# Transposed attention weights leave PSUM in one instruction of 1024 columns instead of two of 512

**Trace summary.** The page is one execution under the profiler, slowest core; times in us unless marked ns, Lnnn a source line. Parts: engine busy times, 40 slices in busy tenths (PEclk is TensorE's granted clock), DMA queues, the critical chain, the costliest instruction groups (busy, mean ns, idle before and its releaser), DMA issues.

```text
span 2859.0 us, 71762 instructions
## 1 busy us (share of the span) xinstructions
PE 2217.9 (78%) x26079; PEld 1707.8 (60%) x26079; DVE 1791.5 (63%) x4077; ACT 1481.8 (52%) x3860; POOL 1421.2 (50%) x1373
## 2 busy tenths in 40 slices
PE   0759999999999662697668685776777559799996
PEld 0438888888888532343227443554555458799995
DVE  5537777776777527647777656887888453333355
ACT  1437778777777511006664246888888222223321
POOL 2319889888989444000160004565556217522257
PEclk9889999999999965898898787999999759999998
DMA  5441121112111244000000243122222312222223
GB/s 148 125 132 25 25 47 25 44 28 45 27 31 40 50 151 143 0 0 0 0 0 0 91 155 60 31 42 33 30 37 37 106 61 75 67 86 86 82 76 117
DMA packets 266136, 168.74 MB, mean 59 GB/s; under 512 B 100988, under 2 KB 261270, under 8 KB 265622
## 3 DMA queue, kind: packets, MB, share of 16 engines
q1 hardware_dynamic: 259734, 148.31, 20.3%
q0 software_dynamic: 6144, 16.79, 1.9%
HBM read 98.29 MB, written 66.62 MB: 58 GB/s over the span
## 4 chain that ended last, share of the span: by engine, by line
POOL 34%; PE 33%; issue 19%; DVE 7%; ACT 3%; SPq 2%; DMA 1%; DVEq 1%; POOLq 1%; ACTq 0%
POOL q_blocks L643 10%; POOL q_blocks_rel L648 8%; POOL weights L655 7%; PE psum L1752 6%; PE psum L1160 4%; PE psum L249 3%; PE psum L1764 3%; PE psum L1216 2%; POOL job_yg L1639 2%; POOL xs_dr L1630 2%; POOL xh L1647 2%; POOL ff_a L1134 2%; PE psum L761 2%; PE psum L731 2%; PE psum L720 1%
## 5 line engine op out<-in xcount | busy, mean ns | idle before, releaser
L643 POOL TENSOR_TENSOR q_blocks<-q_b,block 128x256 f16<-128x256 f16 x512 | 384.0, 772 | 181.9 <-DMA q_by_i<-q_dr 103.9
L839 ACT ACTIVATE weights_t<-psum 128x512 f16<-128x512 f32 x512 | 278.9, 594 | 236.8 <-PE psum L731 236.2
L731 PE MATMUL psum<-ident,weights 128*128 128x128 f32 x2048 | 292.7, 288 | 137.8 <-POOL weights L655 131.0
L904 DVE SCALAR_TENSOR_TENSOR weights_t<-psum,weights_t 128x512 f16<-128x512 f32 x512 | 327.9, 680 | 43.0 <-ACT weights_t L839 42.7
L731 PEld LDWEIGHTS psum<-ident,weights 128*128 128x128 f32 x2048 | 232.5, 146 | 197.4 <-DVE weights_t L904 142.4
L655 POOL TENSOR_TENSOR weights<-weights,recip 128x1024 f32<-128x1024 f32 x128 | 242.2, 1892 | 199.3 <-DVE recip L899 199.3
L648 POOL TENSOR_TENSOR q_blocks_rel<-q_by_i,block 128x512 f16<-128x512 f16 x256 | 298.9, 1168 | 0.0
L823 ACT ACTIVATE weights<-masked_scores,negmax 128x256 f32<-128x256 f32 x512 | 253.1, 502 | 21.1 <-DVE negmax L894 21.1
L881 DVE TENSOR_REDUCE negmax<-psum 128x4 f32<-128x1024 f32 x128 | 156.8, 1225 | 161.4 <-PE psum L720 161.4
L823 ACT ACTIVATE weights<-psum,negmax 128x256 f32<-128x256 f32 x512 | 235.9, 488 | 10.8 <-DVE negmax L881 10.8
L1647 POOL TENSOR_TENSOR xh<-xh,xh 128x512 f16<-128x512 f32 (+1 forms) x142 | 128.4, 914 | 206.6 <-ACT xh L1814 205.3
(11 more groups left out here) (282 smaller groups left out, 4451.8 us busy)
## 6 DMA issues: line engine op xcount, KB each, us to landing
xs_dr<-zeros SPq DMA_DIRECT2D x6, 1664.0 KB, 14.9
job_x<-xs_dr SPq DMA_DIRECT2D x39, 256.0 KB, 2.9
y_dr<-job_y SPq DMA_DIRECT2D x39, 256.0 KB, 2.1
cin<-in_ctx SPq DMA_DIRECT2D x18, 512.0 KB, 3.8
v_b<-v_dr SPq DMA_DIRECT2D x36, 256.0 KB, 3.2
v_dr<-vo SPq DMA_DIRECT2D x16, 512.0 KB, 2.9
k_dr<-k_part SPq DMA_DIRECT2D x64, 128.0 KB, 1.9
q_b<-q_dr SPq DMA_DIRECT2D x108, 64.0 KB, 3.5
```

The lines of the kernel that those rows point to most:

```text
L643: nc.gpsimd.tensor_tensor(out_, src.unsqueeze(2).broadcast_to((P, GC, 8, IN)), block[:, :].unsqueeze(1).unsqueeze(3).broadcast_to((P, GC, ...
L731: ins = nc.tensor.transpose(psum[:, 4 + kt, g * P:(g + 1) * P], t["w"][n % NW][:, g, kt * P:(kt + 1) * P], ident[:, :])
L839: nc.scalar.mul(t["wt"][n % 2][HI][:, kt, :], psum[:, 4 + kt, :], A_UP).then_inc(wt_hi, 1)
L904: nc.vector.scalar_tensor_tensor(t["wt"][n % 2][LO][:, kt, :], psum[:, 4 + kt, :], A_UP, t["wt"][n % 2][HI][:, kt, :], ALU.mult, ALU.subtr ...
```

**Starting point.**

| what | value |
|---|---|
| time, median of 3 | 2858.44 us (2857.95 to 2861.86) |
| profiled execution, its own time | 2861.01 us |
| its span in the trace | 2859.0 us |
| TensorE busy (matmul) | 2217.9 us, 78% |
| VectorE busy | 1791.5 us, 63% |
| ScalarE busy | 1481.8 us, 52% |
| GpSimd busy | 1421.2 us, 50% |
| ScalarE evacuation (L839), 512 of 128x512 | 278.9 us, mean 594 ns |
| VectorE evacuation (L904), 512 of 128x512 | 327.9 us, mean 680 ns |

**Reference program.**

```python
# first attention, with position tables by (query, key) distance
scores = (einsum('bnqd,bnkd->bnqk', q, k) + einsum('bnqd,qkd->bnqk', q, k_bias)) / sqrt(DH)
w = softmax(scores, axis=-1)
heads = einsum('bnqk,bnkd->bnqd', w, v) + einsum('bnqk,qkd->bnqd', w, v_bias)
# second attention, with a mask
scores = einsum('bhqd,bhkd->bhqk', Qh, Kh) * SCALE
scores = where(mask == 0, 1e-20, scores)
A = softmax(scores, axis=-1)
out = einsum('bhqk,bhkd->bhqd', A, Vh)
```

**Patch.** In both attentions the two halves `kt` of a round share one step of each semaphore: the transposes wait once for the whole low part of the round before, signal once after all eight, and each engine evacuates both banks in one instruction of 1024 columns.

```diff
                 def transposes(it, n):
                     pe.wait_ge(w_ready, it * NB2 + n + 1)
+                    pe.wait_ge(wt_lo, it * NB2 + n + 1)
                     for kt in range(2):
-                        pe.wait_ge(wt_lo, 2 * (it * NB2 + n) + kt + 1)
                         for g in range(GC):
                             ins = nc.tensor.transpose(psum[:, 4 + kt, g * P:(g + 1) * P],
                                                       t["w"][n % NW][:, g, kt * P:(kt + 1) * P], ident[:, :])
-                        ins.then_inc(t_ps, 1)
+                    ins.then_inc(t_ps, 1)
 
                 def values(it, n):
...
-                    pe.wait_ge(wt_lo, 2 * (it * NB2 + n) + 4)
+                    pe.wait_ge(wt_lo, it * NB2 + n + 2)
...
                 def evacuate(it, n):      # ScalarE
                     act.wait_ge(v_done, it * NB2 + NB2 + n - 1)
-                    for kt in range(2):
-                        act.wait_ge(t_ps, 2 * (it * NB2 + n) + kt + 1)
-                        nc.scalar.mul(t["wt"][n % 2][HI][:, kt, :], psum[:, 4 + kt, :], A_UP).then_inc(wt_hi, 1)
+                    act.wait_ge(t_ps, it * NB2 + n + 1)
+                    nc.scalar.mul(t["wt"][n % 2][HI][:, :, :], psum[:, 4:6, :], A_UP).then_inc(wt_hi, 1)
...
-                dve.sem_inc(wt_lo, 2)
+                dve.sem_inc(wt_lo, 1)
...
                 def evacuate(it, n):      # VectorE
-                    for kt in range(2):
-                        dve.wait_ge(wt_hi, 2 * (it * NB2 + n) + kt + 1)
-                        nc.vector.scalar_tensor_tensor(t["wt"][n % 2][LO][:, kt, :], psum[:, 4 + kt, :], A_UP,
-                                                       t["wt"][n % 2][HI][:, kt, :], ALU.mult, ALU.subtract
-                                                       ).then_inc(wt_lo, 1)
+                    dve.wait_ge(wt_hi, it * NB2 + n + 1)
+                    nc.vector.scalar_tensor_tensor(t["wt"][n % 2][LO][:, :, :], psum[:, 4:6, :], A_UP,
+                                                   t["wt"][n % 2][HI][:, :, :], ALU.mult, ALU.subtract
+                                                   ).then_inc(wt_lo, 1)
```

**Outcome.** The kernel needs nearly the same time, 0.31% more.

The changed kernel takes 2871.26 us (median of 6, 2862.86 to 2874.48) beside 2861.91 us for the kernel before in the same runs: a ratio of 1.0031, 95% interval 1.0017 to 1.0044, about 9 us slower. The profiled execution has a span of 2867.5 us, 8.5 us more than before.

A forecast was written before the change was run, and what follows sets the result against it. The second attention's closed loop, 6.43 us per two rounds, was taken as the pace; 0.47 us more per round over 128 rounds is 61 us, about three quarters counted as 45 us, giving 2903 us, range 2872 to 2930.

The forecast's parts named there:

- the base: Whole kernel: the forecast loss of 45 us is added to the time before, which gives 2903 us.
- other waits: Second attention, rounds at batch edges: paced by something else than the loop, so about three quarters of 61 us counted.
- First attention: TensorE busy 528.47 of 550 us there, so the merge moves little: 0 us, give or take 5.
- Widths: Instructions of 1024 columns: about 1.05 us on ScalarE, 1.22 on VectorE, against 1.09 and 1.29 for two halves.
- The loop: Second attention, scaling to scaling over two rounds: 6.43 us becomes 7.38 by lost overlap of halves, 0.47 per round more.
- The second loop: Second attention: transposes need the whole subtraction of the round before, about 3.6 us per round, near the same pace.
- three quarters of 0.47: Second attention: share of the loss per round counted over 128 rounds, 45 us of 61.
- The other side: Second attention: ScalarE's and VectorE's own work paces rounds; saves about 0.14 us per round, near 2840 us; faster 0.09.

**Why the prediction was wrong.**

The forecast was 2903 us (2872 to 2930), 45 us slower; the kernel became 9 us slower, just under the range.

**The main cause.** Two effects of nearly the same size met in the second attention. VectorE's loop of 16 rounds jumps back to its start six times there; in the kernel before each of these turns loaded instructions while VectorE stood still. The merge slowed the rounds: with no instruction loads at the turns in either kernel, halves took 453.8 us from first to last scaling (the kernel before, its VectorE loop only moved by 60 idle instructions) and the merged kernel 486.8 us, 33.0 us more, at about the same granted clock of TensorE (0.96 and 0.95). At the same time the change made VectorE's program shorter, and its loop no longer loaded instructions at its six turns: the kernel before took 477.9 us, and the same loop moved took 453.8 us, 24.1 us less. 33.0 less 24.1 is the 8.9 us by which the second attention grew, from 477.9 to 486.8 us, and that is the measured outcome. That the kernel came out slower, as forecast, was the merge's doing; that the loads gave back less than the merge took was luck.

**The step that failed** is the base. The forecast added its loss to the time before as if all else stayed, and put the long rounds down to "other waits" at batch edges. One long round in sixteen was no batch edge but the turn of VectorE's loop, in the middle of a batch: VectorE stood still there for 2.12 and 1.01 us with no wait that the profile shows, and instruction packets came in. These 24 us, about 4.0 us for each of six turns, went with the change. They are 24 of the 36 us between the 45 us forecast and the 9 measured; the other 12 are the size of the merge's loss, 33.0 us where 45 were counted. That the place of the loop alone decides the loads for a loop of 291 instructions is shown both ways: moved by 60 idle instructions, the halves lost their loads (34 packets became 5); a merged loop padded to 291 instructions ran without loads in 499.0 us, and with them in 532.6 us once 44 idle instructions ahead put it where the loop of the kernel before stood. The changed kernel's own loop has 243 instructions and also stands elsewhere; which of the two spares it the loads was not separated.

**First attention: right.** It was forecast to stay, because TensorE is full there. TensorE was busy 530.19 of the same 550 us after, 528.47 before; from GpSimd's first to its last block of queries it went from 758.3 to 754.4 us. That is within what runs differ by: over all the traces here it took 753.6 to 760.5 us with halves (three kernels) and 753.6 to 761.1 us merged (five).

**Widths: right.** Forecast 1.05 us on ScalarE and 1.22 on VectorE for 1024 columns; measured 1.023 and 1.225.

**The loop: right in kind, too large in sum.** The scaling, transposing, evacuating and subtracting of a round was said to lengthen from 6.43 to 7.38 us per two rounds by losing the overlap of halves. In the same rounds of the changed kernel it took 7.42 us: 1.95 to the transposes, 1.18 to ScalarE, 1.06 to VectorE, 1.23 there, 2.00 back to the scaling. The second loop that was named, transposes that wait for the whole subtraction of the round before, about 3.6 us per round, closed in part: TensorE's waits for it in the second attention rose from 3.4 to 43.7 us, and in the rounds shown the transposes followed each other after 3.61 us (1907.46 to 1911.07).

What was too large is the share of rounds that pay. Over all of them the merge cost 33.0 / 127, 0.26 us per round, where three quarters of 0.47 were counted. The 6.43 us was not the pace of most rounds: from scaling to scaling the four pairs of a batch's eight rounds took 6.97, 8.22, 6.99 and 6.53 us with the halves moved (means of twelve batches), and 7.77, 8.38, 7.24 and 7.33 us merged. The first and the last pair lost 0.80 us each, near the 0.95 forecast, the others 0.16 and 0.25. The pair that the forecast read is a third one, and its 6.43 and 7.42 us are the shortest time of that pair with halves and the longest merged. It fits the smaller sum that VectorE's waits for TensorE in the second attention fell from 24.0 us with the halves moved to 3.7 us: part of the delay filled time in which it waited anyway.

That the lost overlap is the cost, and not the wide instruction, is shown by a kernel that keeps the single semaphore step but lets each engine write two instructions of 512 columns in the second attention: it lost 36.0 us against the moved halves (489.8 less 453.8), 3.0 more than with wide instructions. How the loss divides between the three hand-overs that the single step delays was not measured apart.

**The other side** named, that the engines' own work sets the pace and shorter instructions win 18 us, did not come: VectorE's wait for ScalarE grew from 31.2 to 68.0 us over the same stretch of 415 us. Its saving exists, as the 3.0 us.

**Left open.** With the merge in the first attention alone the kernel took 2834 us, with both attentions in halves and the loop moved 2846, though their second attentions took 453.2 and 453.8 us. These 12 us lie elsewhere. In the profiled executions the first attention had 1.4 of them (759.1 us merged, 760.5 in halves), and 6.5 came between the first attention and the projections ahead of the second, where neither kernel has the merge; the cause of those stays open.

**What to carry to other kernels.**

When, as here, a pair of engines hands tiles on through PSUM in a closed loop, each half signalled by itself lets the second engine start while the first still works; one wide instruction saves a little (here 1.023 us instead of two of 0.594 on ScalarE, 1.225 instead of two of 0.680 on VectorE) and the single step that comes with it pays with the overlap. Before costing an edit inside a hardware loop, look at the turn of that loop in the trace: standstills by "issue" and packets on an instruction queue there are a cost that an edit ahead of the loop or inside it may remove or bring back, as 60 and 44 idle instructions did here, so a change is best compared with a copy of the kernel before in which only the place of the loop is moved. Here the best was to keep the halves in the second attention and have its loop run without loads: three kernels that did took 2834, 2837 and 2846 us.

**What the runs showed of the hardware.**

VectorE's loop of 291 instructions loaded instructions at every turn or at none, by where it stood: 34 packets in 415 us, or 5 after 60 idle instructions ahead of it. A load cost 4.0 us per turn with halves (24.1 us over six turns), more than the 3.1 us in which VectorE itself stood still, and 5.6 us with merged rounds (33.6 over six), where it stood still for 3.4 us.

TensorE's clock goes with the difference. At the turn shown TensorE waited 3.83 us for the scaling that VectorE had held up, and the granted clock then fell from its upper level to the lower one (1.00 and 0.50 in the profile; 2.4 and 1.2 GHz). In the 20 us after each of the six turns the mean granted clock was 0.74 to 0.91 with loads and 0.91 to 1.00 without in halves, and 0.66 to 0.74 with loads and 0.91 to 1.00 without in merged rounds. The same eight transposes, before the turn shown and after it:

```profile
1931.26 1.09 PE L731 MATMUL psum<-ident,weights 128*128 128x128 f32 x8
...
1941.85 1.96 PE L731 MATMUL psum<-ident,weights 128*128 128x128 f32 x8 [3.83 <-POOL weights L655]
```

How much of a turn's price is the clock's was not measured apart.

The Trainium skill, page "Runtime: NRT & Kernel Launch", section "Instruction fetch mechanics", says that instructions are fetched ahead in sequence and that a taken branch whose target is outside the part held makes a fetch before the engine goes on. The trace agrees: the standstills sit at the branch back alone, and vanish with the packets. The same section of the Trainium skill has fetches of 16 KiB. Here the packets of VectorE's queue were about 8 KB each (0.28 MB in 34), and only those of the other queue that carries instructions, q8, about 16 KB (3.06 MB in 187).

Forty-eight register and semaphore instructions per turn, which do no work, cost 12.2 us over the second attention (499.0 less 486.8), about 0.10 us per round: three such instructions in a round are not free in a loop that VectorE helps to close.
